# Where three sampled halves are summed beside the last self-attention stage, and how many gathers are issued ahead of the last stage

### Which function is being tuned?

```python
x = x + _L0_xattn_ref(_layernorm(x), ctx_1024, ...)      # softmax attention to the context
x = x + _L0_ffn_ref(_layernorm(x), ...)                  # self attention + 8 experts, top 2
x = x + _L1_xattn_ref(ctx_1024, ctx_1024, _layernorm(x), mask_BxS2_if0, ...)
x = x + _L1_ffn_ref(_layernorm(x), ...)                  # encoder, 8 experts, decoder, layer norm

def _L1_xattn_ref(k, v, q, mask, ...):                   # H = 16 heads of 32, NK = 5 points each
    ...
    loc_x = jnp.mod(ref + off + loc, sign_lens[:, None, None, None])
    ix = ((loc_x / (key_len - 1) * 2.0 - 1.0 + 1.0) * key_len - 1.0) / 2.0
    x0 = jnp.floor(ix); dx = ix - x0
    i0 = x0.astype(jnp.int32); i1 = i0 + 1
    sk = 0.5 * (w0 * _gather_pad0(Kh, i0) + w1 * _gather_pad0(Kh, i1))
    sv = 0.5 * (w0 * _gather_pad0(Vh, i0) + w1 * _gather_pad0(Vh, i1))
    scores = jnp.einsum('bhqd,bhqkd->bhqk', Qh / math.sqrt(HD), sk)
    attn = jax.nn.softmax(scores, axis=-1)
    ctx = jnp.einsum('bhqk,bhqkd->bhqd', attn, sv)
    ...
```

### What does the change do?

The pieces of halves 16, 17 and 18 are placed by the helper `three`, which the stage `self1a` uses already, with its first head at 4: halves 16 and 17 follow each other from head 4 on, the scores of half 18 begin at head 13, its exponential stands at step 3 of head 14, and the 14 output pieces are in head 15, four to a step. BEGUN, the number of gathers of half 21 that are issued in `self1b` and not in `out`, is 12 and no longer 8. What is computed is the same.

```diff
@@ class Samples
     PIECES, SCORED = 24, 10
-    BEGUN, SOON = 8, 24
+    BEGUN, SOON = 12, 24
@@ def program
-
-        prompt, prompt_weights = {}, {}
-        for head, n in ((1, 16), (6, 17), (11, 18)):
-            pieces, weights = spread(head, (0, 1, 1, 2, 2, 3), (n,))
-            prompt.update(pieces)
-            prompt_weights.update(weights)
         own(1, "1b", positions(1, part=1, smp=smp, done=(19,)), part=1, smp=smp, beside=beside_own_b,
-            sums=prompt, weigh=prompt_weights)
+            **three(4, (0, 1, 1, 2, 2, 3), 13, 16))
```

### Where does the old version spend its time?

One profiled execution on the slowest core, in us unless ns is written; L12 is line 12 of the kernel. 1 busy time (PEld: TensorE's weight loads), 2 busy tenths in 40 slices (PEclk: granted clock), 3 DMA queues, 4 the chain that ended last, 5 costly groups with the idle time before them and its releaser, 6 DMA issues. The chain is left out here.

```text
span 3879.9 us, 39434 instructions
## 1 busy us (share of the span) xinstructions
PE 3401.8 (88%) x13568; PEld 1898.0 (49%) x13568; DVE 2295.5 (59%) x3962; ACT 1314.5 (34%) x1694; POOL 1373.8 (35%) x1381
## 2 busy tenths in 40 slices
PE   8999699999899899959999979998948848796886
PEld 6777444444478744434444437783323323333344
DVE  4342466666453366557888847666858764554552
ACT  2111045555420046504555542002514513131332
POOL 1111100000000000016667751775437777777730
PEclk9999799999999989978999989998978978898986
DMA  6444612221241232134444324325325463212210
GB/s 201 145 158 137 136 33 49 40 42 34 86 153 34 61 99 55 30 97 91 94 101 104 88 86 159 119 85 152 96 59 152 109 163 85 75 54 84 66 35 14
DMA packets 337823, 355.08 MB, mean 92 GB/s; under 512 B 207904, under 2 KB 215008, under 8 KB 337264
## 3 DMA queue, kind: packets, MB, share of 16 engines
q1 hardware_dynamic: 269232, 210.17, 20.4%
q0 software_dynamic: 55168, 136.70, 12.4%
q10 hardware_dynamic: 13248, 5.95, 0.6%
HBM read 255.91 MB, written 96.76 MB: 91 GB/s over the span
## 5 line engine op out<-in xcount | busy, mean ns | idle before, releaser
L518 POOL DMA_INDIRECT smp_rows<-table,smp_idx x1280 | 1293.1, 1010 | 1055.4 <-issue 462.5
L1250 DVE TENSOR_REDUCE cross_mx<-cross_ps_a 128x1 f32<-128x512 f32 x1024 | 658.7, 685 | 267.9 <-PE cross_ps_a L1099 247.0
L1220 ACT ACTIVATE cross_p<-cross_ps_b 128x1024 f32<-128x1024 f32 x512 | 496.5, 1021 | 417.0 <-PE cross_ps_b L1120 412.0
L1109 PE MATMUL cross_ps_o<-cross_p,cross_v 128*33 128x512 f32 x2048 | 490.6, 600 | 0.0
L1099 PE MATMUL cross_ps_a<-cross_kst,cross_qst 96*128 96x512 f32 x1024 | 431.7, 474 | 60.5 <-DVE cross_oT L1305 51.5
L1099 PEld LDWEIGHTS cross_ps_a<-cross_kst,cross_qst 96*128 96x128 f32 x1024 | 183.3, 196 | 371.2 <-issue 156.7
L743 POOL IOTA self_pos_i<- 128x640 int32 x1 | 1.6, 1621 | 910.4 <-POOLq L86 910.4
L1120 PE MATMUL cross_ps_b<-cross_qst,cross_kst 97*128 97x512 f32 x1024 | 287.0, 402 | 0.3 <-PE cross_ps_o L1109 0.3
L1120 PEld LDWEIGHTS cross_ps_b<-cross_qst,cross_kst 97*128 97x128 f32 x1024 | 191.7, 191 | 53.6 <-issue 12.1
L1250 DVE TENSOR_REDUCE self_mx<-self_ps_a 128x1 f32<-128x512 f32 x256 | 164.9, 686 | 88.5 <-PE self_ps_a L1099 81.8
L1109 PEld LDWEIGHTS cross_ps_o<-cross_p,cross_v 128*33 128x33 f32 x2048 | 98.1, 110 | 229.2 <-issue 201.9
(11 more groups left out here) (465 smaller groups left out, 5651.6 us busy)
## 6 DMA issues: line engine op xcount, KB each, us to landing
smp_rows<-table,smp_idx POOLq DMA_INDIRECT x1280
table<-proj_kv POOLq DMA_DIRECT2D x32, 512.0 KB, 8.7
cross_kst<-k_hi SPq DMA_DIRECT2D x64, 256.0 KB, 5.8
moe_raw<-in_L_ffn_W_experts SPq DMA_DIRECT2D x16, 1024.0 KB
v<-proj_vo POOLq DMA_DIRECT2D x8, 1056.0 KB, 5.8
cross_v<-v SPq DMA_DIRECT2D x32, 264.0 KB, 6.6
proj_x<-in_ctxT SPq DMA_DIRECT2D x8, 1024.0 KB
k_hi<-proj_kh POOLq DMA_DIRECT2D x8, 1024.0 KB, 4.8
```

The source lines that it names most:

```text
L518: pool.indirect_dma_start(self.rows[u][:, s, :], None, table, bass.IndirectOffsetOnAxis(self.idx[u][:, s:s + 1], 0)).then_inc(self.gathere ...
L1109: mm = pe.matmul(ps_o[u % 2][64 * i:64 * i + V1, :], v[u][:, s if KT == 1 else 2 * s + i, :], p[s % PR][:, i * HALF:(i + 1) * HALF], start ...
L1220: act.activation(p[s % PR][:, :], ps_b[s % 2][:, :], ACT.Exp, scale=SCALE).then_inc(exp_done[s % 2], 1)
L1250: dve.tensor_reduce(mx[:, a, i:i + 1], ps_a[i][:, :], X, ALU.max).then_inc(a_free[i], 1)
```

### What were the times without the change?

| what | value |
|---|---|
| time, median of 3 runs | 3879.07 us (3877.11 to 3881.72) |
| the profiled execution's own time | 3881.72 us |
| its span in the trace | 3879.9 us |
| granted TensorE clock, mean | 0.922 |
| TensorE matmul busy | 3401.8 us (88%) |
| VectorE busy | 2295.5 us (59%) |
| ScalarE busy | 1314.5 us (34%) |
| GpSimd busy | 1373.8 us (35%), nearly all gathers: 1280 issues, 1010 ns each |

### Faster or slower?

The kernel now needs 0.77% more time.

The changed kernel takes 3911.3 us, the median of 4 runs (3906.56 to 3913.64), against 3880.39 us for the kernel before. The ratio is 1.0077, with a 95% interval of 1.0059 to 1.0094: it is slower by 30 us. The execution profiled took 3914.26 us, its span is 3912.4 us.

The account below looks back on a forecast made before the run. The later of GpSimd and VectorE was to end self1b, now GpSimd with its gather queue. The last stage starts 31 us later and gives back 4: 3879 + 31 - 4 = 3906 us, range 3892 to 3914.

Parts of the forecast that it names:

- Which engine ends the stage: End of self1b: GpSimd and VectorE ended it together before; after, GpSimd ends at 3184.0, 30.6 us after VectorE's old end.
- wait for half 19's rows: VectorE in self1b: it will wait some 12 us for these rows, hidden behind GpSimd's end.
- Half 16 three heads later makes half 18's gathers 30 us later: GpSimd's queue in self1b: three heads of 10 us each move the gather's start from 2983.54 to about 3013.5.
- the 31 of the forecast: Barrier ending self1b: the last stage starts 31 us later, as GpSimd ends later.
- 132 gathers without a wait take 170.5 us: GpSimd's queue from half 18 on in self1b: 132 gathers at 1.29 us each, so GpSimd ends at 3184.0.
- VectorE saves 1 to 2 us by carrying no pieces in heads 1 to 3: VectorE in self1b: about 1 loaded head fewer at full pace, a gain of 1 to 2 us.
- Four gathers ahead of the last stage give back 4 us: Last stage: 4 more gathers done, 5 us ahead, shorten its samples' waits for rows; 4 us given back.
- The strongest way to the other side: Last stage bound by gather waits and weight loads, barrier not waiting for GpSimd's queue: 3877 us, 2 us faster; faster 0.04.

### Why was the prediction right, and where its terms missed?

**The main cause.** The change makes the kernel 30 us slower because half 16 is summed three heads later, and GpSimd, which has two row buffers, can't issue the gathers of half 18 until then. Its queue stood 42.19 us where it had stood 5.28. All later gathers of the stage follow without a gap, the barrier at the stage's end waits for the last of them (3190.23 us, VectorE had been done at 3171.28), and the last stage starts late. The placement alone, with BEGUN back at 8, cost 27 us by the medians (19 to 35) and 22 in its trace; BEGUN 12 alone cost 3, not told apart from nothing; with the first piece back in head 1 the queue stood 7.92 us at half 18 and the loss fell to 11 us.

**Which engine ends the stage.** The prediction said that GpSimd and VectorE ended the stage together before and that GpSimd alone would end it after. Right: after, VectorE stood 24.53 us at the barrier, against 4.86 before. That its wait for half 19's rows would be some 12 us and hidden was right too (10.91 us).

**Half 16 three heads later makes half 18's gathers 30 us later.** Right: with the placement alone they started 73.3 us after the end of head 0, before 43.3, and the three heads that now carry no pieces took 10.0 us each. In the profiled execution of the whole change it was 76.9, as head 4 took 15.2 us there at a low TensorE clock, and 11.6 with the placement alone. This is most of why the stage was 35.5 us longer in that execution, and not the 31 of the forecast.

**132 gathers without a wait take 170.5 us.** Right: they took 3190.23 - 3019.22 = 171.0 us. The price per gather, 1.29 us, came from 128 gathers of the trace before, start to end of the whole run of them. The rows' own length, 0.95 us for most, would have given 125 us. The Trainium skill, page "Perfetto Trace Analysis", section "GPSIMD Engine Instruction", advises to time GpSimd's instructions by the spacing of their starts, not by the reported duration. The trace agrees: the starts of all gathers were 1.25 us or more apart.

**VectorE saves 1 to 2 us by carrying no pieces in heads 1 to 3.** This step failed. Heads 1 to 15 took 3096.17 - 2940.26 = 155.9 us before and 156.8 with the placement alone; with the whole change 160.6, where the clock fell. Heads 1 to 3 are 10.0 us each as forecast, but heads 8 to 12, which had been 10.0 to 11.6, were 11.2 to 11.6 with the placement alone. Nothing of it reaches the end, as VectorE doesn't end the stage.

**Four gathers ahead of the last stage give back 4 us.** The size was near by luck: the last stage was 5.1 us shorter in the trace, 716.6 us and not 721.7. The mechanism was wrong. The forecast took VectorE's waits for gathered rows as time on the path. But with the same placement and only 8 gathers ahead VectorE waited 37.2 us for rows and not 14.6, and the last stage was as short, 716.7 us; with 1 gather ahead VectorE waited 59.2 us, and the stage was 3.7 us longer. In the kernel before it waited 27.2 us; with 12 gathers ahead and the old placement it waited 16.6 us, and the stage took 720.4 us. So nearly all of that wait is hidden in the last stage, and over the traces of the six kernels its length does not follow it. What shortened it in the profiled execution is in part TensorE's clock: one burst of 64 matmuls of L1901 took 20.89 us at a granted clock of 1.00, and 23.66 us in the trace before, where the clock was 0.89 over the 24.5 us from its start. The other 2.3 us are not explained.

**The strongest way to the other side.** It was that the time would be 2 us lower if the barrier didn't wait for GpSimd's queue. The barrier does wait for it: with 11 gathers fewer in the stage (BEGUN 1) the stage was 17.2 us shorter, and in the traces of all six kernels VectorE's first work behind the barrier came 4.7 to 5.6 us after GpSimd's last issue ahead of it.

So the total of 3906 us was near the measured 3911.3 because the two terms that carry it, 30 us for three heads and 1.29 us for a gather, were right. The two that missed were small: 1 to 2 us that were not on the path, and a refund that the waits for rows don't give. Without the refund the same sum would have come to 3910.

### What carries over to other kernels?

When work is moved later, ask which buffer it frees and who fills that buffer next. Here 30 us came from the start of a queue of 132 transfers, while no engine's busy time changed. Then walk that queue to the end of the stage and compare it with the engine that ended the stage before: with two engines level, what slows either counts in full and what speeds up one counts nothing. And a wait in the list of an engine is worth only what the stage's length shows when it grows: 22.6 us more of it cost nothing here, and 44.6 us more cost 3.7 at most.

### What was not expected of the hardware?

TensorE's granted clock fell in the middle of a head in the profiled execution of the change, behind a short gap in the matmul row. Busy times and clock in stretches of 8 us around head 4 (columns: stretch and its length, busy us and instructions of PE, PEld, DVE, ACT and POOL, granted clock, DMA share, GB/s):

```profile
2964.00:2972.00 8.00, 7.66 (x34) 2.97 (x33) 6.63 (x12) 4.86 (x7) 6.47 (x6) 1.00 0.54 137
2972.00:2980.00 8.00, 6.97 (x21) 2.90 (x19) 7.08 (x13) 2.53 (x3) 3.82 (x4) 0.80 0.53 132
2980.00:2988.00 8.00, 7.84 (x25) 2.81 (x26) 3.74 (x11) 3.88 (x7) 0.00 (x0) 0.56 0.00 0
2988.00:2996.00 8.00, 7.58 (x30) 2.65 (x28) 6.89 (x16) 3.93 (x7) 0.00 (x0) 1.00 0.51 115
```

In slices of 1 us the clock was 1.00 (2.4 GHz) up to 2976 us, 0.50 (1.2 GHz) from 2977 to 2987 and 1.00 again from there, and head 4 took 15.2 us. With the first piece in head 1 the same came in head 5 (15.3 us), and with the placement alone it did not come. Ahead of the fall the matmul row had stood 0.93 us for VectorE, as it had, for 0.92 us, with the placement alone (first row: changed kernel; second: placement alone):

```profile
2975.11 1.10 PE L1099 MATMUL self1b_ps_a<-self1b_kst,self1b_qst 96*128 96x512 f32 x2 [0.93 <-DVE self1b_mx L1250]
```

```profile
2972.59 1.10 PE L1099 MATMUL self1b_ps_a<-self1b_kst,self1b_qst 96*128 96x512 f32 x2 [0.92 <-DVE self1b_mx L1250]
```

The changed kernel's clock fell once more, about 1 us behind a gap of 0.92 us that ended at 3023.40 us, and head 8 took 12.6 us. The Trainium skill, page "TensorE: Matmul & The Clock Gate", section "What's actually happening", ties the low clock to idleness and the high one to activity. The falls in these rows come behind a gap in the matmul row, which agrees, but nearly the same gap brought no fall in another trace; what decides between the two is open. It costs the time little here, 3.6 us of the start of half 18's gathers in that execution.
